# Forty extra TensorE products in the pauses of a four-layer transformer kernel

## The chip, the cores and the metric

The kernel runs on one core of one Trainium2 chip. The metric is the device time of one execution in microseconds (us), as the median of several runs; a profiled execution gives the trace. Five engines work side by side, each on its own queue of instructions: TensorE (PE; its weight loads are shown as PEld), VectorE (DVE), ScalarE (ACT), GpSimd (POOL) and SyncE (SP, which here only issues DMAs). They wait for each other by semaphores. The profile also shows the clock that TensorE was granted, as a share of its full speed: 1.00 is 2.4 GHz and 0.50 is 1.2 GHz.

## What is computed

The reference takes 32 x 128 tokens with 128 features and runs four layers over them. Each layer adds a cross-attention with 16 heads of 8 features to the tokens, then a feed-forward block. Cut to its frame:

```
x = x + L0_xattn(layernorm(x), ctx)   # causal mask, no scale
x = x + L0_ffn(layernorm(x))          # 8 experts, top 2, and a shared one
x = x + L1_xattn(layernorm(x), ctx)   # no mask
x = x + L1_ffn(layernorm(x))          # 8 experts, top 1
x = x + L2_xattn(layernorm(x), ctx)   # given mask
x = x + L2_ffn(layernorm(x))          # gated experts on the first 256 tokens
x = x + L3_xattn(layernorm(x), ctx)   # rotary positions, no mask
x = x + L3_ffn(layernorm(x))          # 64 experts, top 8, capacity 64, and a shared one
```

## The kernel before

All tokens stay in SBUF (`x_sb`, 32 tiles of 128 tokens). The program is a row of blocks. Each block has one queue of instructions per engine, written out by hand, and at its end all engines drain and meet in a barrier before the next block starts. A layer is made of these blocks:

- `project` turns the normalized tokens into queries, in 8 groups of four tiles: transposes on PE (L354), a copy on ACT (L327), the query product on PE (L361, and in layer 3 a second one, L363), a copy to `v_sb` on ACT (L331) or, in layer 3, a rotation on DVE. DVE also makes the first widened keys and queries (`kbd`, `qbd`, L276). Layer 0 has three small products at its end (L368), that DVE's last work of the block waits for, and the masks are made there.
- `attend` takes one tile per step, for 38 steps (`LAST = NT + 6`). In step i PE makes the scores of tile i in four parts (L418, 32 of the array's 128 rows; layers 0 and 2 add mask products, L432 and L434), from which DVE takes maxima (L531). Tile i-1 has its maxima turned (L495). Tile i-2 has its scores made again the other way round (L427, L462), from which ACT takes exponentials (L573). Tile i-3 is multiplied with the values (L471). The tiles behind that go through two more transposes (L503, L512), the output product `y` (L521), and the sum into `x_sb` on DVE (L543). So steps 0 and 1 of PE hold only scores and masks, and the last steps hold only transposes and `y`. After the last step DVE works out means and variances (`moments`) for the next layer norm.
- `route` (layers 0, 1 and 3) normalizes the tokens, turns them (L921), multiplies them with the gate's weights (L929), and DVE chooses experts. In layers 0 and 1, PE first makes two groups of the next attention's keys and values (L190, L197) which ACT copies, ahead of the first L921; ACT copies the turned tokens at L891. In layer 3 (`big`) ACT does the normalizing (L873) and the gate's weights are waited for first (`gate_in`).
- `routed_gelu` (layer 1) first makes layer 3's keys and values from the whole context, and then runs 48 sorted blocks of 128 rows through their expert: a transpose (L1303), four products to the hidden layer (L1311, with weights that DVE copies at L1359), a gelu on ACT (L1342), four products back (L1321).

PE takes its instructions in the order of the program; matrices in float32 go through it in two passes, shown as two MATMULs of one product. The places where the change puts something are the end of PE's queue in `project`, the end of each step of `attend` from step 34 on, and the place right behind the first waits in `route` and in `routed_gelu`.

Of the kernel before, what the change touches and what calls it, by code (L numbers as in the profile page):

```python
# [22 lines left out]
NT = 32  # L23
# [97 lines left out]
def ln_scalar(nc, c, act, sems):  # L121

    var_ready, root_ready, _ = sems
    act.wait_ge(var_ready, 1)
    nc.scalar.activation(c.root[:], c.veps[:], ACT.Sqrt).then_inc(root_ready, 1)


def scratch(nc, ctx, prefix, shapes):
# [106 lines left out]
def project(nc, c, layer, own):  # L235
# [13 lines left out]
    with ExitStack() as inner, nc.Block() as block:  # L249
# [93 lines left out]
        @block.tensor  # L343
        def _(pe):
            if layer < 2:
                for g in range(NG - EARLY):
                    context_tensor(nc, c, keys, pe, g)
            for i in range(NG + 1):
                if i < NG:
                    pe.wait_ge(xn_ready, i + 1)  # L350
                    if i >= 2:
                        pe.wait_ge(xt_ready, i - 1)
                    for j in range(GT):
                        last = nc.tensor.transpose(xt_bank[i % 2][:, j * P:(j + 1) * P], xn[:, i % 2, j, :], c.ident[:])  # L354
                    last.then_inc(xt_psum, 1)
                g = i - 1
                if g >= 0:
                    pe.wait_ge(xt_ready, g + 1)
                    if g >= 2:
                        pe.wait_ge(turned if rope else q_ready, g - 1)  # L360
                    last = nc.tensor.matmul(q_bank[g % 2], wq, xnT[:, g % 2, :], start=True, stop=True)  # L361
                    if rope:
                        last = nc.tensor.matmul(other_bank[g % 2], c.wrot[:, 0, :], xnT[:, g % 2, :], start=True, stop=True)  # L363
                    last.then_inc(q_psum, 1)
            if layer == 0:
                pe.wait_ge(bv_wide, 1)
                for n in range(3):
                    last = nc.tensor.matmul(bv_bank[:, n * P:(n + 1) * P], wide[:, n, :], c.wa[:, n + 1, 3, :],  # L368
                                            start=True, stop=True)
                last.then_inc(bv_psum, 1)  # L370


def attend(nc, c, layer, own):
# [10 lines left out]
    score_bank, turned_bank = c.bank[0:3], c.bank[3:6]  # L384
# [9 lines left out]
    def live(t):  # L394
        return 0 <= t < NT
# [7 lines left out]
    with nc.Block() as block:  # L403
# [6 lines left out]
        def _(pe):  # L410
# [64 lines left out]
            for i in range(LAST):  # L475
                fill(i, i - 2, 0)

                if live(i - 3):
                    t = i - 3
                    pe.wait_ge(vx_ready, t + 1)  # L480
                    pe.wait_ge(exp_ready, 4 * t + 2)
                    pe.wait_ge(mt_ready, min(i - 1, NT))
                    if live(t - 2):
                        pe.wait_ge(at_ready, t - 1)
                    values(t, 1)
                    pe.wait_ge(exp_ready, 4 * t + 4)
                    values(t, 0)
                fill(i, i - 2, 1)

                if live(i - 1):  # L490
                    t = i - 1
                    pe.wait_ge(parts_ready, t + 1)
                    if live(i - 3):
                        pe.wait_ge(pv_ready, i - 2)
                    nc.tensor.transpose(mt_turned, c.parts[:, t % 2, :], c.identb[:]).then_inc(mt_psum, 1)  # L495
                if live(i - 4):
                    t = i - 4
                    pe.wait_ge(n_ready, t + 1)
                    if live(i - 3):
                        pe.wait_ge(pv_ready, i - 2)  # L500
                    if t >= 1:
                        pe.wait_ge(at_ready, t)
                    nc.tensor.transpose(at, an[:, t % 2, :], c.ident[:]).then_inc(at_psum, 1)  # L503
                if live(i - 3):
                    t = i - 3
                    pe.wait_ge(pv_ready, t + 1)
                    if t >= 1:
                        pe.wait_ge(n_ready, t)
                    if t >= 3:
                        pe.wait_ge(x_ready, t - 2)  # L510
                    for f in range(2):
                        last = nc.tensor.transpose(back[:, f * P:(f + 1) * P], pvs[:, t % 2, f, :], c.ident[:])  # L512
                    last.then_inc(back_psum, 1)
                if live(i - 5):
                    t = i - 5
                    pe.wait_ge(at_ready, t + 1)
                    if t >= 1:
                        pe.wait_ge(x_ready, t)
                    if live(i - 4):
                        pe.wait_ge(n_ready, t + 2)  # L520
                    nc.tensor.matmul(y, at_sb[:, t % 2, :], wo, start=True, stop=True).then_inc(y_psum, 1)  # L521

        @block.vector
        def _(dve):
# [210 lines left out]
def route(nc, c, layer, experts, top, loads):  # L735
# [8 lines left out]
    big, rows = layer == 3, layer == 1  # L744
# [7 lines left out]
    with ExitStack() as own, nc.Block() as block:  # L752
# [17 lines left out]
        def normal(g):  # L770
            return c.v[:, g * GT:(g + 1) * GT, :] if rows else xn[:, g % RING]

        def turned(g):
            return xnT[:, g % 2, :] if rows else c.xT[:, g * GN:(g + 1) * GN]
# [135 lines left out]
        @block.tensor  # L910
        def _(pe):
            for g in before:
                context_tensor(nc, c, keys, pe, g)
            pe.wait_ge(gate_in, 16)
            for i in range(NG + 1):
                if i < NG:
                    pe.wait_ge(xn_ready, i + 1)
                    if i >= 2:
                        pe.wait_ge(xt_ready, i - 1)
                    for j in range(GT):  # L920
                        last = nc.tensor.transpose(xt_bank[i % 2][:, j * P:(j + 1) * P], normal(i)[:, j, :], c.ident[:])  # L921
                    last.then_inc(xt_psum, 1)
                g = i - 1
                if g >= 0:
                    pe.wait_ge(xt_ready, g + 1)
                    if g >= 2:
                        pe.wait_ge(log_ready, g - 1)
                    for j in range(GT):
                        last = nc.tensor.matmul(log_bank[g % 2][:, j * E:(j + 1) * E], turned(g)[:, j * P:(j + 1) * P],  # L929
                                                gate, start=True, stop=True)  # L930
                    last.then_inc(log_psum, 1)
                if i in beside:
                    context_tensor(nc, c, keys, pe, beside[i])
            for g in behind:
                context_tensor(nc, c, keys, pe, g)
# [293 lines left out]
def routed_gelu(nc, c, w):  # L1229
# [15 lines left out]
    with ExitStack() as own, nc.Block() as block:  # L1245
# [45 lines left out]
        @block.tensor  # L1291
        def _(pe):
            for g in range(NG):
                context_tensor(nc, c, keys, pe, g)
            pe.wait_ge(keys.k_kept, NG)
            pe.wait_ge(keys.v_kept, NG)

            for i in range(NB + Y_LAG):
                if i < NB:
                    pe.wait_ge(block_in[i % XB], 16 * (i // XB + 1))  # L1300
                    if i >= 2:
                        pe.wait_ge(xt_ready, i - 1)
                    nc.tensor.transpose(xt_bank[i % 2][:, 0:P], xb[:, i % XB, :], c.ident[:]).then_inc(xt_psum, 1)  # L1303
                b = i - UP_LAG
                if 0 <= b < NB:
                    pe.wait_ge(xt_ready, b + 1)
                    pe.wait_ge(wide_ready, b + 1)
                    if b >= 2:
                        pe.wait_ge(gelu_ready, b - 1)
                    for k in range(CH):  # L1310
                        last = nc.tensor.matmul(h_bank[b % 2][:, k * P:(k + 1) * P], w1[:, b % WB, k * P:(k + 1) * P],  # L1311
                                                xT[:, b % 2, :], start=True, stop=True)
                    last.then_inc(h_psum, 1)
                b = i - Y_LAG
                if b >= 0:
                    e = pe.value_load(c.block_expert[0:1, b:b + 1], min_val=0, max_val=7)
                    pe.wait_ge(gelu_ready, b + 1)
                    if b >= 2:
                        pe.wait_ge(y_ready, b - 1)
                    for k in range(CH):  # L1320
                        last = nc.tensor.matmul(y_bank[b % 2][:, 0:P], h[:, b % HB, k * P:(k + 1) * P],  # L1321
                                                w["w2"][:, bass.ds(e, 1), k * P:(k + 1) * P].rearrange("d a f -> d (a f)"),
                                                start=k == 0, stop=k == CH - 1)
                    last.then_inc(y_psum, 1)
# [758 lines left out]
```

## Time and profile before

| What | Value |
|---|---|
| Time before, median of 3 runs | 1443.85 us (1441.04 to 1448.38) |
| Time of the profiled execution | 1446.9 us |
| Span of its trace, first to last instruction | 1445.1 us |
| Mean granted TensorE clock over the span | 0.874 of 2.4 GHz |
| PE busy | 1195.3 us, 83% of the span |
| DVE, ACT, POOL busy | 870.0, 661.3 and 476.2 us |

The span is 1.8 us shorter than the time of its execution, and that execution took 3.05 us more than the median of the runs. Busy shares are means over stages with different limits, so they don't say which engine sets the end of a stage. Times in the trace are counted from the span's start.

### The profile page before, as it was taken

How to read it: one execution, taken by the hardware profiler on the slowest of the kernel's cores; microseconds unless marked ns; L12 is line 12 of the kernel's file. 1: busy time of each engine (PE TensorE's matmuls, PEld its weight loads, DVE VectorE, ACT ScalarE, POOL GpSimd, SP SyncE). 2: the span in 40 equal slices, each digit the busy share in tenths (PEclk: the TensorE clock that was granted, in tenths of full speed). 3: DMA queues.
4: the chain of work that ended last, by engine and by line, in shares of the span. 5: the costliest groups of instructions: out<-in, count | busy, mean ns of one | idle time of the engine just before them, and what ended most of it. 6: DMA issues, size and time to landing. Idle time of an engine off the chain costs nothing. (4 is left out here: it accounts for less than half of the span.)

```text
span 1445.1 us, 36710 instructions
## 1 busy us (share of the span) xinstructions
PE 1195.3 (83%) x13655; PEld 797.0 (55%) x13663; DVE 870.0 (60%) x2226; ACT 661.3 (46%) x1633; POOL 476.2 (33%) x965
## 2 busy tenths in 40 slices
PE   6999997999899987899549999974799985496640
PEld 4566665566466655599525566543366655254430
DVE  4577756555678865633454555546778865783335
ACT  4355655222466664266433444442366666252210
POOL 0345511000255510624223343300155510177860
PEclk9799998999899999899868999987799995696555
DMA  6000002900000012123100000000000002503337
GB/s 195 1 3 3 3 3 64 289 10 1 1 3 2 3 41 93 52 84 95 54 13 1 3 2 3 2 22 39 0 3 2 2 2 71 204 31 53 53 40 290
DMA packets 70666, 66.43 MB, mean 46 GB/s; under 512 B 10656, under 2 KB 63968, under 8 KB 69728
## 3 DMA queue, kind: packets, MB, share of 16 engines
q1 hardware_dynamic: 62304, 54.67, 11.6%
q0 software_dynamic: 8192, 9.45, 3.4%
q8 instruction: 112, 1.84, 0.5%
q14 instruction: 58, 0.48, 0.1%
HBM read 39.65 MB, written 24.43 MB: 44 GB/s over the span
## 5 line engine op out<-in xcount | busy, mean ns | idle before, releaser
L531 DVE TENSOR_REDUCE a_m<-psum 128x4 f32<-128x512 f32 x512 | 329.6, 686 | 196.6 <-PE psum L434 88.5
L573 ACT ACTIVATE a_pt<-psum 128x512 f32<-128x512 f32 x512 | 294.2, 600 | 265.7 <-PE psum L462 265.7
L418 PE MATMUL psum<-h_kbd,v_sb 32*128 32x512 f32 x1024 | 318.3, 672 | 14.2 <-PEq L249 11.4
L427 PE MATMUL psum<-h_qbd,k_T 32*128 32x512 f32 x768 | 229.7, 653 | 0.0
L471 PE MATMUL psum<-a_pt,v_x 128*32 128x128 f32 x4096 | 138.4, 276 | 1.0 <-ACT a_at L601 1.0
L618 POOL CAST max_parts<-a_m 128x16 bf16<-128x16 f32 x128 | 25.3, 198 | 338.2 <-DVE a_m L531 338.2
L462 PEld LDWEIGHTS psum<-a_mt,minus_sb 32*128 32x128 bf16 x2048 | 85.8, 94 | 84.3 <-issue 69.5
L418 PEld LDWEIGHTS psum<-h_kbd,v_sb 32*128 32x128 f32 x1024 | 90.6, 191 | 65.2 <-issue 37.0
L471 PEld LDWEIGHTS psum<-a_pt,v_x 128*32 128x32 f32 x4096 | 104.0, 109 | 14.6 <-issue 1.6
L462 PE MATMUL psum<-a_mt,minus_sb 32*128 32x128 bf16 x2048 | 108.6, 216 | 0.0
L642 POOL TENSOR_SCALAR h_kbd<-k_T,head_of 128x512 f32<-128x512 f32 x84 | 57.3, 696 | 133.5 <-SPq L403 133.5
L434 PE MATMUL psum<-mask_sb,ident_rows 32*128 32x512 bf16 x1024 | 80.1, 382 | 0.0
L642 POOL TENSOR_SCALAR h_qbd<-v_sb,head_of 128x512 f32<-128x512 f32 x112 | 76.4, 695 | 0.0
L427 PE MATMUL psum<-h_qbd,ctx_T 32*128 32x512 f32 x256 | 76.2, 652 | 0.0
L190 PE MATMUL psum<-ctx_T,w_attn 128*128 128x512 f32 x64 | 43.6, 770 | 33.5 <-PEq L1133 9.2
L1342 ACT ACTIVATE e_h<-psum,e_w 128x128 f32<-128x128 f32 x192 | 54.9, 368 | 30.4 <-PE psum L1311 30.4
L427 PEld LDWEIGHTS psum<-h_qbd,k_T 32*128 32x128 f32 x768 | 64.7, 186 | 2.2 <-issue 1.2
L434 PEld LDWEIGHTS psum<-mask_sb,ident_rows 32*128 32x128 bf16 x1024 | 35.1, 94 | 50.1 <-issue 36.7
L595 ACT ACTIVATE a_mt<-psum 128x128 bf16<-128x128 bf16 x128 | 34.7, 271 | 54.3 <-PE psum L495 54.2
L1773 DVE TENSOR_SCALAR x_ys<-psum,x_rows 64x128 f32<-64x128 f32 x64 | 22.4, 350 | 57.5 <-DMA sum_rows<-x_ys,w_sumidx 40.3
L1270 POOL DMA_INDIRECT v_sb<-slots_y,w_slot x32 | 30.9, 964 | 74.6 <-DMA slots_y<-e_y 65.4
L1691 POOL DMA_INDIRECT sum_rows<-x_ys,w_sumidx x32 | 50.8, 1588 | 12.6 <-issue 7.9
(282 smaller groups left out, 2461.9 us busy)
## 6 DMA issues: line engine op xcount, KB each, us to landing
sum_rows<-zero_row SPq DMA_DIRECT2D x1, 8448.0 KB, 37.3
end_sums<-sum_rows SPq DMA_DIRECT2D x16, 512.0 KB, 8.3
w_up<-in_f_up SPq DMA_DIRECT2D x1, 4096.0 KB, 17.6
slots_x<-zero_row SPq DMA_DIRECT2D x2, 1536.0 KB, 9.9
e_xb<-slots_x SPq DMA_DIRECT2D x48, 64.0 KB
slots_y<-e_y SPq DMA_DIRECT2D x48, 64.0 KB
w_w<-in_f_w SPq DMA_DIRECT2D x1, 2064.0 KB, 8.9
ctx_T<-in_ctxT SPq DMA_DIRECT2D x4, 512.0 KB, 6.0
```

The source lines that it names most:

```text
L190: last = nc.tensor.matmul(k_bank, s.wk, src, start=True, stop=True)
L418: return nc.tensor.matmul(score_bank[job % 3], c.qT[r, tokens(t)], c.kbd[r, t // GT % 2, :, within(t)], start=True, stop=not masked)
L427: nc.tensor.matmul(turned_bank[job % 3], c.keys[layer][r, tokens(t)], c.qbd[r, t // GT % 2, :, within(t)], start=True, stop=False)
L434: return nc.tensor.matmul(bank, c.ident_rows[r, s, :], c.mask[r, side, s].rearrange("p h k -> p (h k)"), start=False, stop=stop)
L462: last = nc.tensor.matmul(turned_bank[(4 * st + n) % 3][:, j * P:(j + 1) * P], c.minus[r, j, :], mt[r, st % 2, :], start=False, stop=j == 3)
L471: last = nc.tensor.matmul(pv[32 * g:32 * g + 32, f, :], c.vx[:, t % 2, h, :], pt[:, t % 2, h, :], start=odd == 0, stop=odd == 1)
L531: nc.vector.reduce_max(m[:, t % 2, 4 * r:4 * r + 4], score_bank[job % 3].rearrange("p (h k) -> p h k", h=4), AX).then_inc(maxed, 1)
L573: nc.scalar.activation(pt[:, t % 2, 4 * r:4 * r + 4, :].rearrange("p h q -> p (h q)"), turned_bank[job % 3], ACT.Exp, scale=scale).then_in ...
L595: nc.scalar.activation(mt[:, t % 2, :], mt_turned, ACT.Identity).then_inc(mt_ready, 1)
L642: last = nc.gpsimd.tensor_scalar(wide[:, g % 2, j, :], of[:, g * GN:(g + 1) * GN], c.head_of[:, j:j + 1], 1.0, ALU.mult, ALU.mult)
L1342: last = nc.scalar.activation(h[:, b % HB, k * P:(k + 1) * P], h_bank[b % 2][:, k * P:(k + 1) * P], ACT.Gelu, bias=w1[:, b % WB, FF + k:FF ...
L1691: nc.gpsimd.indirect_dma_start(c.sum_rows[:, :], bass.IndirectOffsetOnAxis(ap=c.sum_idx[:, y:y + 1], axis=0), ys[:, y % 2, :], None, compu ...
```

## The change

A new function `hold_clock` issues `count` products of the identity with the four 128 x 128 matrices of layer 0 (512 columns, float32) into a PSUM bank whose content nobody needs. They have no semaphores and nobody reads what they make. It is called at the end of each `project` (4, 3, 3 and 6 products in layers 0 to 3), once in each of the steps 34 to 37 of each `attend`, behind the wait for the gate's weights in layer 3's `route` (4 products), and ahead of the sorted blocks in `routed_gelu` (4 products). That makes 40 products in a run. Nothing is removed or moved.

```diff
+def hold_clock(nc, c, bank, count):
+
+
+    for _ in range(count):
+        nc.tensor.matmul(bank, c.ident[:], c.wa[:, 0].rearrange("p n f -> p (n f)"), start=True, stop=True)
...
                 last.then_inc(bv_psum, 1)
+            hold_clock(nc, c, c.bank[7], (4, 3, 3, 6)[layer])
...
                     nc.tensor.matmul(y, at_sb[:, t % 2, :], wo, start=True, stop=True).then_inc(y_psum, 1)
+                if i >= NT + 2:
+                    hold_clock(nc, c, score_bank[0], 1)
...
             pe.wait_ge(gate_in, 16)
+            if big:
+                hold_clock(nc, c, c.bank[7], 4)
             for i in range(NG + 1):
...
             pe.wait_ge(keys.v_kept, NG)
+            hold_clock(nc, c, c.bank[7], 4)
 
             for i in range(NB + Y_LAG):
```

## Rows read from the trace of the kernel before

**Rows 1.** Busy time by stretch: length, each engine's busy us (instructions), clock, DMA.
```profile
45.72:62.79 17.07, 17.07 (x97) 8.83 (x97) 6.44 (x10) 1.36 (x3) 6.32 (x13) 0.50 0.00 1
219.80:223.21 3.41, 3.41 (x11) 2.38 (x11) 3.24 (x15) 2.42 (x4) 0.00 (x0) 0.50 0.75 208
382.95:387.05 4.10, 3.36 (x13) 1.47 (x14) 2.95 (x5) 0.00 (x0) 2.82 (x5) 1.00 0.00 0
387.05:393.88 6.83, 6.83 (x34) 3.34 (x32) 3.49 (x6) 1.36 (x3) 3.65 (x9) 0.50 0.01 4
533.83:540.65 6.82, 4.95 (x13) 3.35 (x14) 5.33 (x25) 3.77 (x7) 0.00 (x0) 0.50 0.41 128
608.92:612.33 3.41, 3.41 (x19) 3.41 (x18) 1.15 (x3) 1.33 (x6) 2.80 (x3) 0.50 0.17 58
754.21:759.11 4.90, 4.18 (x26) 1.72 (x26) 1.64 (x3) 0.00 (x0) 2.59 (x3) 1.00 0.02 3
759.11:772.77 13.66, 13.07 (x61) 6.40 (x65) 4.80 (x8) 1.11 (x3) 3.88 (x10) 0.50 0.00 0
1035.59:1049.24 13.65, 11.70 (x40) 5.53 (x42) 7.25 (x13) 1.36 (x3) 6.46 (x13) 0.50 0.00 0
```

**Rows 2.** Timeline of PE, projections' ends and attentions' starts of layers 0, 1, 3.
```profile
45.48 1.89 PE L418 MATMUL psum<-h_kbd,v_sb 32*128 32x512 f32 x4 [2.79 <-PEq L249]
...
379.80 2.12 PE L361 MATMUL psum<-p_xnT,w_attn 128*128 128x512 f32 x4
382.95 0.70 PE L418 MATMUL psum<-h_kbd,v_sb 32*128 32x512 f32 x3 [1.03 <-PEq L249]
...
1029.20 1.02 PE L363 MATMUL psum<-p_xnT,w_rot 128*128 128x512 f32 x2
1036.80 1.23 PE L418 MATMUL psum<-h_kbd,v_sb 32*128 32x512 f32 x3 [6.58 <-PEq L249]
```

**Rows 3.** DVE's maxima (L531) alone, by stretch: layer 0, layer 2, layer 2.
```profile
47.70:57.25 9.55, 3.86 (x6) 0.50 0.00 0
756.15:758.71 2.56, 1.29 (x2) 1.00 0.00 0
762.85:766.99 4.14, 1.29 (x2) 0.50 0.00 0
```

**Rows 4.** Timeline of PE: the turning of tile 1's maxima, layers 1 and 3.
```profile
394.56 0.23 PE L495 MATMUL psum<-ident_bf,max_parts 128*128 128x128 bf16 x1
...
1050.12 0.23 PE L495 MATMUL psum<-ident_bf,max_parts 128*128 128x128 bf16 x1
```

**Rows 5.** Timeline of PE, layer 0's last y and the starts of routes 0, 1.
```profile
216.76 0.46 PE L521 MATMUL psum<-w_attn,a_at 128*128 128x128 f32 x2 [0.47 <-DVE x_sb L543]
219.11 1.37 PE L190 MATMUL psum<-ctx_T,w_attn 128*128 128x512 f32 x2 [1.88 <-PEq L403]
...
536.46 2.05 PE L190 MATMUL psum<-ctx_T,w_attn 128*128 128x512 f32 x2 [1.87 <-PEq L403]
```

**Rows 6.** Timeline of ACT: the first turned tokens of routes 0, 1 and 3.
```profile
225.04 0.59 ACT L891 ACTIVATE v_sb<-psum 128x512 f32<-128x512 f32 x1
...
542.78 0.59 ACT L891 ACTIVATE r_xnT<-psum 128x512 f32<-128x512 f32 x1
...
1197.10 0.57 ACT L891 ACTIVATE v_sb<-psum 128x512 f32<-128x512 f32 x1
```

**Rows 7.** Timeline of SP: the issue of route 3's gate weights.
```profile
1191.97 0.33 SPq L778 DMA_DIRECT2D w_gate<-in_f_gate  x1
```

**Rows 8.** DMA issues: count, KB each, median us from issue to landing.
```profile
w_gate<-in_f_gate SPq DMA_DIRECT2D x1, 32.5 KB, 1.8
```

**Rows 9.** Timeline of PE, the first sorted blocks.
```profile
607.14 0.41 PE L1303 MATMUL psum<-ident_sb,e_xb 128*128 128x128 f32 x2 [0.73 <-ACT last_values L209]
608.60 1.76 PE L1311 MATMUL psum<-e_xT,e_w 128*128 128x128 f32 x8 [1.05 <-DVE e_w L1359]
...
613.20 0.28 PE L1311 MATMUL psum<-e_xT,e_w 128*128 128x128 f32 x1
```

## The prediction

> **What bounds the kernel now.** I read the granted clock first, then PE's timeline around each place that the change touches, then the engine that takes over behind it. PE is the busiest engine, and inside the attentions it works without a pause, so its clock sets their pace. The table by stretch shows where it had half its clock [rows 1]. All four attentions start in such a stretch or run into one: layer 0 for 17.07 us, layer 1 for 6.83, layer 2 for 13.66, layer 3 for 13.65. Routes 0 and 1 begin in one (3.41 and 6.82 us), and so do the sorted blocks (3.41).
>
> Two kinds of stretches have to be told apart in these rows. In layers 0 and 3 the attention begins at 45.48 and 1036.80, behind pauses of 2.79 and 6.58 us [rows 2], and the clock is down by then or 0.24 us later. In layers 1 and 2 it begins at 382.95 and 754.21 at the full clock, and loses it after 4.10 and 4.90 us in which PE was busy for 3.36 and 4.18 us [rows 1]. PE made nothing but scores there (and masks in layer 2), on 32 of its 128 rows. So the clock also falls without a pause, in an attention's first two steps, and products issued ahead of those steps can delay that fall but are over when it comes.
>
> **What the change costs by the piece.** A product of the new kind is a float32 product of 128 x 512, as L363: two passes, the first 0.43 us ahead of the second's start (1.02 us for both, and the profile gives 0.59 as the length of one) [rows 2]. So a product takes 0.86 us of PE at the full clock, and n of them 0.86 n + 0.16. At half clock the same shape took 2.05 us for two passes [rows 5], 1.7 us a product in a row. The 40 products add 34 us of PE time; what matters is how much of each group has no pause to lie in.
>
> **Behind projections.** The barrier needs all engines, PE drained. In layer 1 PE's pause is 1.03 us [rows 2], and three products take 2.7, so the attention starts later by 1.6 us if the barrier's own work can still lie in the pause, and by 2.7 if none can; the barrier needs a part of the pause, and I take 1.8. Layer 2 runs the same code with the same count: 1.8. In layer 0 four products take 3.6 us against a pause of 2.79, 0.8 to 3.6 later; the pause is DVE's there, and I take 0.9. In layer 3 six products take 5.3 us and lie inside 6.58: nothing. If DVE's work there became shorter, they would show.
>
> What they bring: layers 0 and 3 now start as layers 1 and 2 did, at the full clock, and I let them keep it for 4.5 us, between the 4.10 and the 4.90. For layer 3 there is a direct reading, because layer 1 runs the same unmasked code from a start at the full clock. From the first score to the turning of tile 1's maxima, layer 1 took 394.56 - 382.95 = 11.61 us and layer 3 took 1050.12 - 1036.80 = 13.32 us [rows 2, 4]: 1.7 us less. The bounds are nothing (the clock falls in the 1.3 us of pause that is left) and 2.5. For layer 0 I take the pace of maxima in layer 2, the other masked one: 1.28 us each at the full clock, 2.07 at half, a ratio of 0.62 [rows 3]. Layer 0's maxima came every 1.59 us at half clock (six in 9.55) and so should come every 0.98. In 4.5 us that is 4.6 maxima, which took 7.3 us: 2.8 less, and 1.9 less after the 0.9 of waiting (from 0.9 more to 3.7 less). For layers 1 and 2 I take no gain: their clock fell with PE at work, and they start as before, only later. The bound on the other side is that a later fall pays the wait back, 0 each. Sum behind projections: -1.9 + 1.8 + 1.8 - 1.7 = 0.0 us.
>
> Here a rule speaks for more. The Trainium skill, "TensorE: Matmul & The Clock Gate", section "Why this matters for your kernels", asks to leave no long idle gaps between bursts of matmuls, so that the clock does not drop. By that rule alone the attentions would keep their clock once the pauses are filled; the traces of layers 1 and 2 don't agree, as the clock went with PE busy for 82% and 85% of the stretch before. What the rule would make of the time is the first rival. A sentence of the same page speaks against the change: "For modeling, the ramp penalty is <1% of a typical kernel span" (section "What's actually happening"), so that some 14 us would be all there is to win. The rows don't agree: the four starts alone are 51.2 us at half clock [rows 1], 3.5% of the span.
>
> **In attentions' last steps.** Step 34's product lies in the wait for DVE's division. Step 35's product starts about when PE would begin its wait of 0.47 us for the last sum, takes 0.86 less what it can hide, and holds up the last `y` by 0.1 to 0.4 us. The products of steps 36 and 37 take 1.9 us in the pause of 1.88 in which DVE ends the block [rows 5]: 0.0 to 0.3 later. I take 0.2 us for an attention at the full clock. In layers 1 to 3 the clock went down at 533.83 and about the same place of the others, so that the last `y` itself ran at half; that comes back, some 0.2, and I set these three to nothing. Behind layer 0 the clock should now hold over the start of route 0: of 3.41 us at half, which began 0.7 us into the context products at 219.11 [rows 1, 5], half is 1.7 us. Context, copies and turned tokens follow each other there, up to L891 at 225.04 [rows 6], and DVE's choice of experts waits for what comes behind; 1.5 less. Behind layer 1 the context ran at half from 536.46 to 540.65, so 2.1 at most up to L891 at 542.78; 2.0 less. Layer 2's feed-forward waits for its weights and layer 3's route has no context: 0. Sum: 0.2 - 1.5 - 2.0 = -3.3 us (from -4.5 to +0.8).
>
> **In route 3.** The gate's weights are issued at 1191.97 and land 1.8 us later [rows 7, 8], so four products run from about 1193.8 to 1197.3 at the full clock. ACT normalizes two groups first and is free for the turned tokens at 1197.10 without having waited [rows 6], so a turn that ends at 1198 costs it 0.9; ACT then is the engine that paces the route, and the faster turns give 0.3 of it back: +0.6 us. If the clock is down when they start, the products take 6.9, and it is +4. If nothing waits, 0.
>
> **Ahead of sorted blocks.** PE waits for the last context copy and starts the first block at 607.14; its only pause is then 1.05 us for DVE's copy of the weights [rows 9]. Four products move the first transposes to 610.6 and the first L1311 from 608.60 to about 611.2. At the full clock four products with 128 columns take half of the 1.76 us read here. The third block's L1311 stood at 613.20, behind a stretch at half clock [rows 1, 9]; from 611.2 a product of 0.9, a gelu of four pieces and a second product of 0.9 bring it to 614.5. PE has no slack in the blocks that follow, so +1.3 us stays (0 if a pause later swallows it, 3.4 if the clock would not have fallen in this run).
>
> **Sum:** 0.0 - 3.3 + 0.6 + 1.3 = -1.4 us, on the profiled 1446.9: 1445.5. That execution is 3.05 above the median of the runs, so I forecast 1443.85 - 1.4 = 1442.5. This is within 0.5% (7.2 us), about what a measurement of this kernel can tell from no change.
>
> **The rivals.** First: the clock holds through the attentions' starts. Then the stretches at half shrink by 38% in layers 0 and 2 (30.7 us: 11.7 less) and, as DVE paces layers 1 and 3 sooner, by some 30% there (19.3 us from the starts on: 5.8 less). Less the waits of 0.9 + 1.8 + 1.8 that is -13.0 in place of 0.0, and 1429.5 us. For it speaks that PE is then busy without a gap; against it the two falls in rows 1. It decides if layer 1 or 2 keeps 1.00 past its second step. Chance 0.16.
>
> Second, slower: the products run at half clock themselves, in the attentions' last steps. There step 35's takes 1.7 and holds up `y` by 1.0, and the two behind it take 3.4 in a pause of 1.88, 1.5 more: 2.5 for each of four attentions, 10 us, and the 3.5 of the routes are gone. That is 1442.5 + 13 = 1456 us. It decides if the clock is down before step 35. Against it: the clock was full until the last `y` in layer 1 and past it in layer 0. Chance 0.06.
>
> Third: the products don't hold anything and the clock falls where it fell. Then layer 0 pays 0.9, layers 1 and 2 pay 3.6, the tails 0.8, route 3 0.6, the blocks 1.3: +7.2, 1451 us. Chance 0.08, half of it past 0.5%.
>
> A mixture, in which one more attention keeps its clock for a while, is some 1437 us, chance 0.10.
>
> **How the numbers follow.** The forecast has 0.60. Its bounds, all together, are 10.7 less and 12.8 more, but they don't fall together; 4 either side is fair. Faster by over 0.5%: the first rival, half of the mixture, and 0.04 of the forecast, 0.25. Slower: the second, half of the third, 0.10. The rest, 0.65, is no change. The range reaches up to the third rival and down over the mixture towards the first: 1433 to 1450.
>
> **What would show it.** Right: attentions 1 and 2 begin 1.5 to 2 us later behind their projection, all four starts have full clock for 4 to 5 us and lose it, routes 0 and 1 have none at half in their context, the third sorted block is later against the first transposes' old place by 1.3. Wrong: an attention that passes its first three steps at 1.00, or a barrier that PE's products don't delay.

## The result: half a per cent slower

The changed kernel took 1450.71 us (median of 20 runs, 1442.12 to 1462.00) beside 1442.53 for the kernel before (20 runs, 1441.04 to 1449.79): a ratio of 1.0051, 95% interval 1.0036 to 1.0066, or 7.4 us more (5.2 to 9.5). The ratio here and below is the one on record with its interval; it is not the quotient of the two medians, which lie 8.2 us apart. I had forecast 1442.5, within 1433 to 1450. The profiled execution took 1455.43 us, its span 1453.6; it lies 4.7 above the median, so its stretches show kinds and places, and the ratios the prices. The changed kernel's times go with the clock that its runs were granted: 0.886 to 0.891 on average in the five shortest (1442.12 to 1447.01), 0.877 to 0.880 in the five longest (1458.15 to 1462.00).

PE's clock by stretch, in the columns of [rows 1]: each pair is an attention's start, from the first score on, and the half-clock stretch behind it (layers 0, 1, 2, 3); the row at 547.99 is in route 1, the last is the start of the sorted blocks.

```profile
46.43:49.65 3.22, 3.21 (x24) 1.30 (x26) 1.29 (x2) 0.00 (x0) 2.59 (x3) 1.00 0.00 0
49.65:70.13 20.48, 20.48 (x166) 12.67 (x167) 7.73 (x12) 4.08 (x9) 5.96 (x16) 0.50 0.01 2
385.37:390.98 5.61, 4.87 (x19) 1.88 (x19) 4.45 (x8) 0.00 (x0) 4.33 (x7) 1.00 0.01 3
390.98:401.22 10.24, 10.24 (x82) 6.67 (x81) 4.49 (x8) 3.70 (x8) 4.21 (x13) 0.50 0.00 1
547.99:561.65 13.66, 13.66 (x55) 11.59 (x54) 2.96 (x12) 4.41 (x10) 0.00 (x0) 0.50 0.41 173
758.18:763.03 4.85, 4.18 (x26) 1.73 (x26) 1.58 (x3) 0.00 (x0) 2.59 (x3) 1.00 0.00 0
763.03:776.69 13.66, 13.01 (x61) 6.36 (x64) 4.86 (x8) 1.06 (x3) 3.86 (x10) 0.50 0.00 1
1040.68:1042.93 2.25, 1.50 (x7) 0.60 (x8) 1.12 (x2) 0.00 (x0) 2.23 (x3) 1.00 0.00 0
1042.93:1059.99 17.06, 17.06 (x100) 9.31 (x100) 8.01 (x13) 4.09 (x9) 6.31 (x17) 0.50 0.00 1
612.81:623.50 10.69, 10.11 (x63) 7.72 (x64) 3.28 (x9) 4.37 (x17) 8.25 (x9) 1.00 0.31 93
```

All four attentions now start at 1.00 and lose it, as forecast. But the stretches behind are longer than in [rows 1] in three of four (20.48 for 17.07, 10.24 for 6.83, 17.06 for 13.65), with PE at work throughout these three, and route 1 has one of 13.66 us in its middle in place of 6.82 at its start.

Timeline of PE (and ACT, where marked) in the changed kernel: layer 1's last projection product, the added ones (L132) and the first score (answering to [rows 2]), the turning of tile 1's maxima in layers 1 and 3 ([rows 4]), the attentions' last turnings, and the starts of routes 0 and 1 ([rows 5]) with ACT's first turned tokens there ([rows 6]), and the third sorted block's first product ([rows 9]).

```profile
221.96 1.10 PE L197 MATMUL psum<-ctx_T,w_attn 128*128 128x512 f32 x2 [0.30 <-PEq L411]
...
226.22 1.08 ACT L901 ACTIVATE v_sb<-psum 128x512 f32<-128x512 f32 x2
...
380.37 2.12 PE L368 MATMUL psum<-p_xnT,w_attn 128*128 128x512 f32 x4
382.33 2.74 PE L132 MATMUL psum<-w_attn,ident_sb 128*128 128x512 f32 x6
385.37 1.13 PE L426 MATMUL psum<-h_kbd,v_sb 32*128 32x512 f32 x6 [0.30 <-PEq L256]
...
396.58 0.29 PE L503 MATMUL psum<-ident_bf,max_parts 128*128 128x128 bf16 x1
...
528.06 0.23 PE L503 MATMUL psum<-ident_bf,max_parts 128*128 128x128 bf16 x1
...
540.31 1.10 PE L197 MATMUL psum<-ctx_T,w_attn 128*128 128x512 f32 x2 [0.30 <-PEq L411]
...
544.58 1.08 ACT L901 ACTIVATE r_xnT<-psum 128x512 f32<-128x512 f32 x2
...
620.54 1.06 PE L1324 MATMUL psum<-e_xT,e_w 128*128 128x128 f32 x8
...
1040.68 1.13 PE L426 MATMUL psum<-h_kbd,v_sb 32*128 32x512 f32 x6 [1.43 <-PEq L256]
...
1053.85 0.29 PE L503 MATMUL psum<-ident_bf,max_parts 128*128 128x128 bf16 x1
...
1186.02 0.23 PE L503 MATMUL psum<-ident_bf,max_parts 128*128 128x128 bf16 x1
```

The kernel before, for comparison: PE's wait for DVE in layer 1's first steps, and the last turnings of layers 1 and 3:

```profile
384.83 4.57 PE L418 MATMUL psum<-h_kbd,v_sb 32*128 32x512 f32 x10 [0.74 <-DVE a_m L531]
...
524.21 0.23 PE L495 MATMUL psum<-ident_bf,max_parts 128*128 128x128 bf16 x1
...
1179.77 0.23 PE L495 MATMUL psum<-ident_bf,max_parts 128*128 128x128 bf16 x1
```

Read them as lengths. Layer 1's first score comes 5.00 us behind the last projection product where it came 3.15 behind it [rows 2]: 1.85 of waiting, forecast 1.8. From first score to last turning it took 528.06 - 385.37 = 142.69, before 524.21 - 382.95 = 141.26: 1.43 more, forecast 0. Layer 3 came to tile 1's turning 13.17 us behind its first score, before 13.32, forecast 11.61; to the last in 145.34, before 142.97. So layer 3's start gained 0.15 us and the way from there lost 2.5; in all it takes 2.4 us more, where 1.7 less was forecast.

### The profile page after: what moved, and what is told of

It reads as the page before. It is cut to its first block and busy times, and to the rows that moved or that the text cites. A ratio compares the mean times of both kernels' runs of the same rounds, so it can differ in the third digit from the quotient of the medians.

```text
span 1453.6 us, 36869 instructions
## 1 busy us (share of the span) xinstructions
PE 1229.9 (85%) x13735; PEld 813.9 (56%) x13743; DVE 871.8 (60%) x2226; ACT 660.0 (45%) x1633; POOL 474.0 (33%) x965
## 3 DMA queue, kind: packets, MB, share of 16 engines
q8 instruction: 112, 1.84, 0.5%
## 5 line engine op out<-in xcount | busy, mean ns | idle before, releaser
L435 PE MATMUL psum<-h_qbd,k_T 32*128 32x512 f32 x768 | 232.7, 660 | 0.0
```

Source lines behind the costliest of these rows:

```text
L435: nc.tensor.matmul(turned_bank[job % 3], c.keys[layer][r, tokens(t)], c.qbd[r, t // GT % 2, :, within(t)], start=True, stop=False)
```

## The experiments

Three theories stood at the start. Theory A: a product that postpones the fall of the clock only moves it to steps where half clock costs more. B: the forecast's sum. C: the last steps and route 1 are the cause. Each run below is an edit of the kernel before, unless said otherwise. Microseconds are the ratio less 1, times the median of the kernel before measured beside that run (1443.8 to 1445.8).

| run | products added | median us | ratio (95%) | us |
|---|---|---|---|---|
| e1 | all projections | 1452.26 | 1.0052 (1.0032 to 1.0072) | +7.5 |
| e2 | last steps | 1442.69 | 0.9988 (0.9967 to 1.0008) | -1.7 |
| e3 | route 3, blocks | 1449.19 | 1.0034 (1.0015 to 1.0053) | +4.9 |
| e4 | projections 1, 2 | 1451.42 | 1.0036 (1.0011 to 1.0062) | +5.2 |
| e5 | projections 0, 3 | 1442.60 | 0.9982 (0.9967 to 0.9998) | -2.6 |
| e6 | steps 0 to 3 | 1445.37 | 0.9998 (0.9984 to 1.0012) | -0.3 |
| e7 | e5 + e2 + e6 | 1439.22 | 0.9958 (0.9940 to 0.9975) | -6.1 |
| e9 | e5 + e2 + steps 0 to 3 of layers 0, 2 | 1436.17 | 0.9960 (0.9940 to 0.9979) | -5.8 |
| e10 | e5 + e2 | 1443.39 | 0.9981 (0.9960 to 1.0003) | -2.7 |
| e11 | blocks | 1446.61 | 1.0012 (0.9994 to 1.0029) | +1.7 |
| e12 | the change without projections 1, 2 | 1445.90 | 1.0006 (0.9987 to 1.0024) | +0.9 |
| e13 | steps 0, 1 | 1440.50 | 0.9975 (0.9959 to 0.9992) | -3.6 |
| e14 | steps 2, 3 | 1447.39 | 1.0023 (1.0004 to 1.0041) | +3.3 |
| e15 | five each, projections 1, 2 | 1452.95 | 1.0060 (1.0039 to 1.0081) | +8.7 |
| e16 | projection 0, last steps, steps 0, 1 of layers 0 to 2 | 1427.68 | 0.9890 (0.9863 to 0.9917) | -15.9 |

**The parts.** e1, the projections' products alone:

```diff
+            hold_clock(nc, c, c.bank[7], (4, 3, 3, 6)[layer])
```

> Only the products behind the projections (4, 3, 3, 6). Theory A (new): the waits in layers 1 and 2 cost 1.5 to 1.8 us each, and in layers 0, 1 and 3 a clock that falls later into the attention comes back later still, so that attentions 0, 1 and 3 together have 8 to 12 us more at half clock than in the kernel before: 6 to 10 us slower in all. Theory B (the sum of the prediction): the waits of 4.5 us are paid back by the starts of layers 0 and 3, 0.0 us within 2. Theory C (the last steps' products and the routes are the cause): 0 to 2 us slower.

It is as dear as the whole change. In its trace layer 1 had 10.2 us at half, but layers 0 and 3 only 6.8 and 10.2, where the kernel before had 17.1 and 13.7. So A's price came out, but the trace has 10 us less at half where A had 8 to 12 more; that execution (1448.47) was 3.8 us below the median.

e4 and e5 split it:

```diff
+            hold_clock(nc, c, c.bank[7], (0, 3, 3, 0)[layer])
```

> Only the three products each behind the projections of layers 1 and 2. Theory A: waits of 1.5 to 1.8 us in each, and in layer 1 a longer stretch at half clock: 4 to 6 us slower. Theories B and C: the waits alone, 3.0 to 3.6 us slower, and stretches at half clock as long as before (6.8 and 13.7 us).

```diff
+            hold_clock(nc, c, c.bank[7], (4, 0, 0, 6)[layer])
```

> Only the products behind the projections of layers 0 and 3 (4 and 6). Theory A (starts at the full clock are gained, but the clock falls inside the attention and comes back at a place that differs from run to run): attention 3's first maxima 1 us sooner, layer 0's 1 to 2, later stretches at half clock anywhere from 7 to 20 us, in the median 1 us faster to 2 slower. Theory B (the sum of the prediction): 1.9 + 1.7 = 3.6 us faster.

Layers 1 and 2 cost 5.2 us (1.6 to 9.0, which doesn't tell A's 4 to 6 from the 3.0 to 3.6 of B and C). The trace does: e4's rows, layer 1 from the first score on, are those of the changed kernel again, and not the 6.8 us at half of B and C:

```profile
383.08:388.62 5.54, 4.80 (x17) 1.86 (x17) 4.38 (x7) 0.00 (x0) 4.26 (x7) 1.00 0.00 0
388.62:398.86 10.24, 10.24 (x78) 6.71 (x81) 4.56 (x8) 3.70 (x8) 4.28 (x13) 0.50 0.01 2
```

Layers 0 and 3 gave 2.6 (0.3 to 4.8), which agrees with B's 3.6 and excludes the slower half of A's range. The parts' 5.2 - 2.6 = 2.6 is less than e1's 7.5; the intervals are wide enough for that, but it may also be that the parts don't add.

e2, e3 and e11, the rest:

```diff
+                if i >= NT + 2:
+                    hold_clock(nc, c, score_bank[0], 1)
```

> Only the products in attentions' last steps. Theory A: the start of route 0 is 1.5 us faster, and nothing else is lost: 1 to 3 us faster. Theory B: 3.3 us faster (routes 0 and 1 without a stretch at half clock). Theory C: route 1 loses its clock in the middle for two periods as in the changed kernel, 2 to 5 us slower.

```diff
+            if big:
+                hold_clock(nc, c, c.bank[7], 4)
...
+            hold_clock(nc, c, c.bank[7], 4)
```

> Only the four products in route 3 and the four ahead of the sorted blocks. Theories A and C: route 3 costs 1.5 us as in the changed kernel, the blocks start 1.7 us later and give that back before layer 2: 1.5 us slower. Theory B: 0.6 + 1.3 = 1.9 us slower, of which the blocks' 1.3 is still there at layer 2's start.

```diff
+            hold_clock(nc, c, c.bank[7], 4)
```

> Only the four products ahead of the sorted blocks. Theory A: 1.5 us later at the first blocks, given back by layer 2's start: within 1 us of before, so that nearly all of the 4.9 us of the run with route 3 and the blocks lies in route 3. Theory B (the sum of the prediction): 1.3 us slower, still there at layer 2.

The last steps gave half of what B said (1.7, from 4.8 faster to 1.2 slower, so B isn't excluded), and C is wrong on them. e3 cost 4.9 us (2.2 to 7.7), more than the 1.5 to 1.9 of all theories. The blocks make 1.7 of it (0.9 less to 4.2 more, so neither theory is excluded) and route 3, by difference, the rest. PE's and ACT's timeline of e3 in route 3:

```profile
1192.45 6.58 PE L132 MATMUL psum<-w_attn,ident_sb 128*128 128x512 f32 x8 [3.53 <-DMA w_gate<-in_f_gate]
...
1199.50 0.60 ACT L898 ACTIVATE v_sb<-psum 128x512 f32<-128x512 f32 x1 [3.54 <-PE psum L930]
```

Without products in the last steps the clock is down here, four products take 6.58 us, and ACT, which did not wait before [rows 6], waits 3.54. In the changed kernel the products ran at full, but the weights landed later (3.0 us behind their issue, before 1.8 [rows 8]):

```profile
1201.26 3.70 PE L132 MATMUL psum<-w_attn,ident_sb 128*128 128x512 f32 x8 [3.29 <-DMA w_gate<-in_f_gate]
...
1205.44 0.60 ACT L901 ACTIVATE v_sb<-psum 128x512 f32<-128x512 f32 x1 [2.00 <-PE psum L933]
```

e10 and e12 put parts together; e12 is the changed kernel with this line:

```diff
-            hold_clock(nc, c, c.bank[7], (4, 3, 3, 6)[layer])
+            hold_clock(nc, c, c.bank[7], (4, 0, 0, 6)[layer])
```

and e10 leaves out route 3's and the blocks' products as well.

> Products behind the projections of layers 0 and 3 and in the last steps. Theory A: the sum of the runs of the two parts, 2.6 + 1.7 = 4.3 us faster (2 to 7). Theory B (the sum of the prediction): 3.6 + 3.3 = 6.9 us faster.

> The changed kernel without the products behind the projections of layers 1 and 2. Theory A: those cost 5 us, so 2 us slower than before, from equal to 3.5 slower. Theory B: their two waits of 1.8, so 3.8 slower. Theory C (the last steps and route 1 are the cause): 6 us slower.

e10's 2.7 (5.8 faster to 0.4 slower) excludes the 6.9 that B had; A's 4.3 is within. Its trace and e5's show layer 3 from the first score on, e10's with the last steps' products, e5's without:

```profile
1032.00:1034.29 2.29, 1.55 (x7) 0.60 (x8) 1.16 (x2) 0.00 (x0) 2.28 (x3) 1.00 0.00 0
1034.29:1051.35 17.06, 17.06 (x100) 9.34 (x100) 7.97 (x13) 4.09 (x9) 6.28 (x17) 0.50 0.00 1
...
1031.49:1033.09 1.60, 1.13 (x6) 0.30 (x6) 0.47 (x1) 0.00 (x0) 1.59 (x3) 1.00 0.00 0
1033.09:1043.33 10.24, 9.97 (x39) 5.35 (x40) 5.88 (x10) 1.36 (x3) 4.88 (x11) 0.50 0.00 0
```

The traces split here by where the fall meets layer 3. It came 1.6 to 2.0 us behind the first score in e1, e5 and e9, with 10.24 us at half and 142.2 to 142.4 us from first score to last turning (e9 has the last steps' products as well). It came 2.15 to 2.5 us behind in the changed kernel, e8, e10 and e12, with 17.06 at half and 145.3 to 145.5 us.

Taking the six products of layers 1 and 2 away gives back 7.4 - 0.9 = 6.5 us. C, which had e12 6 us slower, is out, and B's 3.8 lies just outside (1.9 faster to 3.5 slower). Route 3 and the blocks cost 0.9 + 2.7 = 3.6 beside the last steps, a difference that isn't clear of zero.

**The changed kernel once more** (e8, a single run, 1449.70 us):

> The changed kernel once more, for a second trace. Theory A: its stretches at half clock in attentions 0 and 3 and in route 1 differ from those of the first trace (20.5, 17.1 and 13.7 us) by 3.4 us or more in at least two of the three places, while attention 1 has 10.2 again. If they are the same within 1 us in all three, the later return is fixed by the change and not by the run.

```profile
49.70:60.00 10.30, 10.30 (x62) 5.26 (x61) 4.61 (x8) 0.76 (x2) 3.87 (x10) 0.50 0.01 2
384.24:394.48 10.24, 10.24 (x79) 6.55 (x82) 4.66 (x8) 3.70 (x8) 4.41 (x13) 0.50 0.00 1
541.30:548.10 6.80, 6.80 (x29) 5.77 (x27) 2.46 (x10) 2.68 (x5) 0.00 (x0) 0.50 0.80 340
...
1039.60:1056.70 17.10, 17.10 (x100) 9.32 (x100) 7.78 (x12) 4.09 (x9) 6.12 (x17) 0.50 0.00 1
```

Layer 0 and route 1 differ from the first trace by 10.2 and 6.9 us, so these two belong to the execution; layer 1's 10.24 and layer 3's 17.1 do not: they stayed.

**Why layer 1 returns later.** A says that the place of the fall among the steps decides, so I put products into the steps themselves. Theory D, its rival, says that pauses alone decide and that such products only take time. e6 and the runs like it have, behind each half fill (half of a step's scores), with `hold_clock` given a width (n of four 128-column parts):

```diff
                 fill(i, i - 2, 0)
+                if i < 4:
+                    hold_clock(nc, c, back, 1, 2)
...
                 fill(i, i - 2, 1)
+                if i < 4:
+                    hold_clock(nc, c, back, 1, 2)
```

> None of the change's products; in their place one of 256 columns behind each half fill of an attention's steps 0 to 3, eight an attention, 0.43 us each at the full clock. Theory A (the clock falls because the first steps' products use 32 of PE's 128 rows, and products on all rows among them hold it): attentions 1 and 2 have 0 to 4 us at half clock in place of 6.8 and 13.7, attentions 0 and 3 still start at half and get the clock back after 7 to 10 us in place of 17.1 and 13.7; worth 14.5 us, less at most 10.2 us for the products (3.4 in the masked layers 0 and 2, 1.7 in layers 1 and 3, whose first two steps wait for DVE): 4 us faster, from 8 faster to equal. Theory D (pauses alone decide, so the products only take time): 7 to 10 us slower, the stretches as long as before.

e7 adds e5's and e2's lines, e9 the same with `masked and i < 4`:

> The products in steps 0 to 3, those behind the projections of layers 0 and 3, and those in the last steps. Theory A: all four attentions start at the full clock and have 0 to 7 us at half, 10 us faster (from 14 to 5 faster). Theory D: as the run with the in-step products alone less 3 us: 4 to 7 us slower.

> Products behind the projections of layers 0 and 3, in the last steps of all attentions, and in steps 0 to 3 of the masked attentions (layers 0 and 2) alone. Theory A: as the run with steps, starts and ends, whose layers 0 and 2 were some 5 and 4 us sooner than before while layers 1 and 3 lost 6 and 5 there: 10 us faster than before (6 to 14), attentions 0 and 2 without a stretch at half clock. If the steps' products cost as much in the masked layers as they save, as the run with the starts and ends alone.

In e6 attentions 1 and 2 had no stretch at half at all, but 0 and 3 kept theirs (17.1 and 20.5 us), and 0.3 us was won in all (2.3 faster to 1.7 slower), so D's 7 to 10 us slower is out. In e7 and e9 attentions 0 and 2 stayed at 1.00, while layer 1's clock fell 1.9 us behind its first score and layer 3's was down for 13.7 and 10.2. The gains, 6.1 and 5.8, were below A's 10 us but within its ranges or at their edge. e7's layer 1 had the products in its steps and lost its clock all the same, with PE at work from the first score on:

```profile
376.94:378.82 1.88, 1.88 (x7) 0.79 (x9) 0.75 (x2) 0.00 (x0) 1.86 (x3) 1.00 0.03 9
378.82:392.48 13.66, 13.66 (x41) 5.19 (x44) 5.70 (x9) 1.36 (x3) 4.58 (x11) 0.50 0.00 1
```

e13 and e14 split the steps, by `i < 2` and `i in (2, 3)`. Rival E says that the wait ahead of the attention makes the longer stretch, and not the place of the fall:

> None of the change's products; 256 columns behind each half fill of steps 0 and 1 of each attention. Theory A (the clock falls in steps whose products use 32 of 128 rows and comes back late if it falls once the turned scores are added to them): in layer 1 no fall in the first two steps, a fall 2 to 6 us later than before, and 7 to 10 us at half behind it; in all 0 to 4 us slower. Rival E (the wait ahead of the attention makes the longer stretch, not the place of the fall): 0 to 3.4 us at half in layer 1, 2 to 4 us faster in all.

> The same products in steps 2 and 3 alone. Theory A: layer 1 loses its clock where it did and has it back after 3.4 us in place of 6.8, the others after 7 to 10 us; the products cost at most 1.7 us an attention and the shorter stretches give 2 to 4 back: 1 to 5 us faster. Rival E: 6.8 us in layer 1 as before, the others too, and 4 to 7 us slower for the products.

e13, layers 1 and 2 from the first steps to their ends:

```profile
383.94:530.00 146.06, 145.82 (x2228) 89.50 (x2232) 110.54 (x247) 91.36 (x221) 71.95 (x192) 1.00 0.01 2
752.00:940.00 188.00, 188.00 (x3055) 112.92 (x3051) 105.79 (x234) 84.43 (x204) 68.23 (x183) 1.00 0.01 2
```

and e14, its stretches at half in layers 0 to 2:

```profile
46.62:67.10 20.48, 20.48 (x120) 10.32 (x120) 7.73 (x12) 2.73 (x6) 6.98 (x18) 0.50 0.00 1
388.00:394.82 6.82, 6.82 (x28) 3.10 (x31) 3.81 (x6) 1.36 (x3) 3.87 (x10) 0.50 0.01 4
760.00:773.70 13.70, 13.43 (x77) 6.27 (x77) 3.57 (x7) 1.36 (x3) 2.28 (x7) 0.50 0.01 1
```

A's numbers fell here, and E's came out, nearly (3.6 faster; 3.3 slower where it had 4 to 7). With products in steps 0 and 1 the clock of layers 1 and 2 does not fall later; it does not fall (layers 0 and 3 had 17.1 us each at half; layer 0 began 1.2 us ahead of its stretch, layer 3 inside it). And products in steps 2 and 3, run at half, bring it back no sooner: 6.82 and 13.70 us as in [rows 1]. Against E's longer wait stood one more reading, theory F: the fall does not move along with the added wait, and what counts is which step of the attention meets it. e15 tells E and F apart with five products for three:

```diff
+            hold_clock(nc, c, c.bank[7], (0, 5, 5, 0)[layer])
```

> Five products in place of three behind the projections of layers 1 and 2, and nothing else of the change. Both attentions wait 1.7 us longer again. Theory F (alignment: the fall stays where three products put it, 20.5 us behind the clock's return in the projection, so the attention meets it 2.7 us behind its first maximum as it did without products): layer 1 has 6.8 us at half again, and the run is 6 to 7 us slower than before, all of it waits of 3.1 and 3.5. Theory E (the longer the wait, the longer the stretch): 10.2 to 13.7 us at half in layer 1, and 8 to 11 us slower.

```profile
390.47:394.43 3.96, 3.22 (x13) 1.37 (x14) 2.81 (x5) 0.00 (x0) 2.76 (x4) 1.00 0.00 0
394.43:401.25 6.82, 6.82 (x32) 3.36 (x31) 3.72 (x6) 1.36 (x3) 3.68 (x10) 0.50 0.01 4
```

With none the fall comes 4.10 us behind the first score and lasts 6.83 [rows 1]; with three, 5.61 and 10.24; with five, 3.96 and 6.82. So the longer wait has the shorter stretch: F is right on it, and E is out. All four traces with three products have 10.24 us. From first score to last turning, layer 1 took 142.65 to 142.69 in the four traces with three products and 141.1 to 141.3 in eight with none or five (e9, with none, lost its clock 1.9 us behind the first score and took 142.28). F's time, 6 to 7 us, was below the 8.7 measured (5.6 to 11.7), which lies in E's 8 to 11; the interval holds both, so the times don't separate the two and the stretches do.

**The version that the runs point to** (e16): (4, 0, 0, 0) behind the projections, e2's last steps, and `layer < 3 and i < 2` in the steps.

> Products of 256 columns in steps 0 and 1 of attentions 0, 1 and 2, four products behind layer 0's projection, and those in the last steps. If the clock is lost in steps 0 and 1 alone and holds behind them: attentions 0 and 2 without a stretch at half, layer 1 too unless its projection ends in one, 6 to 10 us faster than before. If the steps behind need products too, a stretch of 7 us or more in attention 0 or 2 and 3 to 5 us faster, as with the starts and ends.

It beats both kernels: 0.9890 of before (0.9863 to 0.9917), and its gain of 15.9 us is above the 6 to 10 of the expectation's better case. In its trace attentions 0, 1 and 2 take 12.1 us less than before from first score to last turning; 9.5 us more are gained between attention 0's last turning and attention 2's first score, outside the attentions, and what gives all of these isn't settled. The rows are attentions 0, 1 and 2 at 1.00, and the stretch at half that layer 3 still starts with:

```profile
45.62:215.00 169.38, 168.30 (x3288) 111.61 (x3289) 115.22 (x268) 95.23 (x228) 72.27 (x192) 1.00 0.01 3
371.00:520.00 149.00, 147.19 (x2241) 89.87 (x2239) 111.39 (x250) 92.91 (x224) 72.23 (x192) 1.00 0.01 3
737.63:940.00 202.37, 202.37 (x3213) 121.28 (x3215) 109.94 (x244) 90.19 (x218) 72.24 (x192) 1.00 0.01 2
1015.60:1028.60 13.00, 12.26 (x45) 5.91 (x46) 6.50 (x11) 1.36 (x3) 6.46 (x13) 0.50 0.01 1
```

## Why the prediction was wrong

The waits were right; what the clock does behind them was not. One assumption runs through the terms that missed: that behind each product the attention or route goes on as it did before, at the same place of its work.

The 8.8 us between forecast (1.4 less) and result (7.4 more) split in a chain, each kernel against the one before it. The starts of layers 0 and 3 with the last steps (e10) gave 2.7 where 6.9 was forecast: 4.2 missed, which is outside the interval. Route 3 and the blocks on top (e12) cost 3.6, forecast 1.9, and the projections 1 and 2 on top of that 6.5, forecast 3.6; by themselves these two misses are within their intervals.

- **Layers 1 and 2 (forecast 1.8 + 1.8; measured 5.2 alone, 6.5 taken out).** The failed step is "they start as before, only later". The waits are 1.85 in layer 1 and, read in the same way, 1.84 in layer 2. But the clock's fall did not move with the work: layer 1 met it 5.6 us into its steps, and the stretch at half lasted 10.24 us. That is 1.43 more, in all four traces with three products (1.39 to 1.43), and e15 removes it by a further delay. The bound had only a gain in it. Layer 2 started as forecast: 13.66 us at half, the same length.
- **Layers 0 and 3 (forecast -1.9 - 1.7; measured -2.6 in e5).** Alone, the sum holds within its interval; its working doesn't, and together with the last steps the sum fails too (e10). The failed step is "at the full clock, and I let them keep it for 4.5 us", with nothing behind. Layer 3 kept it for 2.25 us and reached tile 1 only 0.15 sooner; then 17.06 us at half followed for 13.65, so that the attention took 2.4 us more (2.5 in e8) where 1.7 less was forecast. This is the largest miss that both traces of the changed kernel share. Layer 0's products cost 0.94 (forecast 0.9) and kept 3.22. Behind that its stretch at half took 20.48 and 10.30 us in two traces of one kernel.
- **Last steps and routes (forecast -3.3; measured -1.7).** Route 0's first turned tokens came 226.22 - 221.96 = 4.26 us behind its first context product, before 5.93 [rows 5, 6]: 1.7 gained, forecast 1.5. Route 1's came 544.58 - 540.31 = 4.27 behind, before 6.32: 2.05 gained, forecast 2.0. But the clock then fell further on in route 1 (547.99, or 541.30 in e8) and the gain was given back there: from route 1's first context product to the start of the sorted blocks took 70.7 us before, 70.7 to 70.8 in e2, e8, e10 and e12, and 72.5 in the changed kernel's first trace. I had priced the fall that went and not the one that came.
- **Route 3 (forecast +0.6).** The products ran at the full clock as forecast, but ACT waited 2.00 in place of 0.9, as the weights landed later; with e8's 1.6 us of landing it waited 0.62, and from layer 3's last turning to the end e8 took what the kernel before took (265.3 us; the first trace 267.6). The case "if the clock is down, +4" is what e3 shows.
- **Sorted blocks (forecast +1.3).** In the changed kernel the third block's first product came 620.54 - 612.81 = 7.73 us behind the start, before 6.06 [rows 9]: +1.7, with no stretch at half. How much of it stays isn't settled (e11).
- **The rivals.** The first (clock held through the starts, 1429.5) did not occur in this change, as no attention kept 1.00 for more than 0.2 us past its second step; e16 reaches its time by other products, so that agreement is no support for its sum. The second didn't either: the last steps' products ran at full. The third had the right time, 1451, by luck: it has the falls where they were, and they did move.

The forecast's four groups were 3.6, -3.6, -3.3 and +1.9; alone they measured 5.2, -2.6, -1.7 and +4.9, together 5.8 of the 7.4 seen; the +4.9 belongs to a route 3 at half clock, which the changed kernel does not have. No single term makes the difference. Why the stretch is 10.24 us where the fall meets layer 1 later, the runs don't say; e14 only shows that products in steps 2 and 3 don't shorten a stretch that has begun.

One reading of the prediction needs a correction: that the clock "also falls without a pause" in layers 1 and 2. PE waited there for DVE, 0.74 us in layer 1 before the fall. e7 shows it better: its layer 1 lost the clock with PE at work for all 1.88 us since the first score. It also leaves a rival open: e13's products filled that wait too, so whether they helped by their height of 128 rows, by their number or by filling the wait isn't shown; no run puts products of 32 rows there.

The Trainium skill, "TensorE: Matmul & The Clock Gate", "Why this matters for your kernels", asks to leave no long idle gaps between matmul bursts. In the changed kernel PE's last pause ahead of the attention is 0.30 us in layer 1 and 1.43 us in layer 3, and both lost the clock all the same. The Trainium skill's sentence on the same page that the ramp costs under 1% of a typical span (section "What's actually happening") is not decided by e16, which won 1.1% (0.8 to 1.4) with layer 3's start still at half.

## What to carry to other kernels

Find the instructions during which the clock falls and try products there, at the price of their own length; it worked in most attentions here and not in all (next section). Ahead of those instructions, behind a barrier, the products cost their length and shifted where the fall landed. Price the new place of a fall, not only the old one's removal: 1.85 us of delay cost layer 1 3.3 by its trace, 1.43 of it behind the fall. And measure parts that share a clock together: starts 0 and 3 and the last steps gave 2.6 and 1.7 alone and 2.7 together, and layer 3's stretch went from 10.24 us (e5) to 17.06 (e10). One trace is not a price here, as layer 0 differed by 10.2 us at half in two traces of one kernel, so take medians, and a second trace of the same kernel.

## What the hardware showed unexpectedly

Four products of 256 columns in steps 0 and 1 of an attention were followed by 1.00 for all of its 140 to 200 us, though nothing is added in its steps 2 to 33 (e13, e16). Over e6, e7, e9, e13 and e16, fifteen attentions had such products and began at 1.00. Eleven kept it to their end; four lost it 0.7 to 2.1 us behind their first score (layer 0 in e6 and e13, layers 1 and 3 in e7). At half clock the products of e14 did not bring it back sooner. Where three attentions kept their clock, the times lay closer together: 1426.14 to 1430.78 for e16 (6 runs), 1441.04 to 1449.79 for the kernel before and 1442.12 to 1462.00 for the changed one (20 runs each); with 6 runs for 20, part of that can be chance.
